# Rotation tables on a queue and semaphore of their own, the 1 MB load last, and GpSimd's work around the rotation reordered

**Trace summary.** How to read it: one execution, slowest core, us unless ns; L and a number is a source line. 1 busy time by engine, 2 the same in 40 slices (tenths; PEclk the granted TensorE clock), 3 DMA queues, 4 the chain that set the end, 5 groups by cost and what they waited for, 6 DMA issues and landing times.

```text
span 307.6 us, 4511 instructions; the slowest of 8 cores (302.5 to 307.6 us)
## 1 busy us (share of the span) xinstructions
PE 271.6 (88%) x1508; PEld 208.8 (68%) x1508; DVE 247.0 (80%) x619; ACT 158.8 (52%) x390; POOL 172.1 (56%) x115
## 2 busy tenths in 40 slices
PE   6459299899999899999989989989989989999953
PEld 5449277565656556788778778778768868788932
DVE  4859959799976464677898898898898898888885
ACT  1024257588796967464653653643643643553500
POOL 8437804603080085079848849849849849558910
PEclk9796859799999999999999999999999999999987
DMA  6830000001000010221021021021011002001000
GB/s 125 149 85 3 0 0 0 2 1 64 6 2 0 0 70 1 67 73 68 1 70 68 0 71 69 0 70 68 0 69 70 0 0 71 1 0 70 0 0 17
DMA packets 7638, 11.03 MB, mean 36 GB/s; under 512 B 2752, under 2 KB 5440, under 8 KB 7616
## 3 DMA queue, kind: packets, MB, share of 16 engines
q1 hardware_dynamic: 7616, 10.75, 12.0%
HBM read 10.62 MB, written 0.13 MB: 35 GB/s over the span
## 4 chain that ended last, share of the span: by engine, by line
PE 66%; DVE 23%; SPq 3%; DMA 3%; ACT 3%; issue 2%; DVEq 0%
PE psum L761 12%; PE psum L763 11%; PE psum L762 11%; PE psum L864 8%; PE psum L927 6%; PE psum L912 6%; PE psum L776 5%; DVE go L1182 3%; DVE v_f L1144 3%; DMA wo_s<-in_wo_t 3%; DVE acc L1144 3%; DVE ctx_lo L1199 2%; DVE m_pad L1171 2%; ACT q_t L572 2%; PE psum L825 2%
## 5 line engine op out<-in xcount | busy, mean ns | idle before, releaser
L586 ACT ACTIVATE prod<-psum,gates 128x128 f32<-128x128 f32 x192 | 54.9, 372 | 54.4 <-PE psum L763 54.4
L1144 DVE SCALAR_TENSOR_TENSOR v_f<-psum,gates,v_f 128x128 f32<-128x128 f32 x256 | 69.5, 342 | 6.5 <-PE psum L763 6.5
L761 PE MATMUL psum<-wv_hi,x_hi 128*128 128x512 f32 x128 | 56.7, 443 | 3.1 <-DVE den L1178 2.1
L763 PE MATMUL psum<-wv_lo,x_hi 128*128 128x512 f32 x128 | 50.4, 394 | 0.0
L762 PE MATMUL psum<-wv_hi,x_lo 128*128 128x512 f32 x128 | 50.3, 393 | 0.0
L1119 DVE TENSOR_REDUCE max_pad<-psum 128x1 f32<-128x1024 f32 x32 | 38.6, 1217 | 9.8 <-PE psum L776 9.4
L622 ACT ACTIVATE prob<-psum 128x512 f32<-128x512 f32 x64 | 34.6, 597 | 15.3 <-PE psum L927 15.0
L393 POOL TENSOR_TENSOR wv_lo<-raw_v,wv_hi 128x1024 fp32r<-128x1024 f32 x8 | 19.4, 2428 | 38.9 <-ACT wv_hi L552 29.6
L1142 DVE TENSOR_SCALAR v_f<-psum,gates 128x128 f32<-128x128 f32 x64 | 19.5, 346 | 24.2 <-PE psum L763 24.0
L1144 DVE SCALAR_TENSOR_TENSOR acc<-psum,go,acc 128x128 f32<-128x128 f32 x128 | 34.5, 342 | 2.4 <-PE psum L763 2.3
L423 POOL TENSOR_TENSOR part<-prod 128x768 f32<-128x768 f32 x16 | 29.5, 1842 | 11.8 <-ACT prod L586 11.8
(11 more groups left out here) (149 smaller groups left out, 527.1 us busy)
## 6 DMA issues: line engine op xcount, KB each, us to landing
raw_v<-in_wv SPq DMA_DIRECT2D x8, 512.0 KB, 3.3
raw_o<-in_wo SPq DMA_DIRECT2D x8, 512.0 KB, 3.2
wqk_s<-in_wqk SPq DMA_DIRECT2D x1, 1024.0 KB, 12.6
x_all<-in_x SPq DMA_DIRECT2D x2, 256.0 KB, 3.3
w_in_s<-in_w_in SPq DMA_DIRECT2D x1, 256.0 KB, 6.1
b_in_s<-in_b_in SPq DMA_DIRECT2D x1, 192.0 KB, 6.2
out<-acc SPq DMA_DIRECT2D x1, 128.0 KB, 1.8
bo_s<-in_bo SPq DMA_DIRECT2D x1, 64.0 KB, 8.7
```

The lines of the kernel that those rows point to most:

```text
L586: ins = act.activation(prod[:, t, e, :], bank[:, e * P:(e + 1) * P], ACT.Copy, scale=gates[:, col:col + 1])
L761: pe.matmul(bank, l_hi, r_hi, start=True, stop=False)
L763: return pe.matmul(bank, l_hi, r_lo, start=False, stop=True)
L1144: ins = dve.scalar_tensor_tensor(out=outs[side], in0=src, scalar=g, in1=outs[side], op0=ALU.mult, op1=ALU.add)
```

**Timings so far.**

| what | value |
|---|---|
| median of 3 runs | 309.03 us (308.95 to 309.73) |
| profiled execution: span of the slowest core, the time that it lists | 307.6 us |
| spans of the 8 cores in it | 302.5 to 307.6 us |
| TensorE matmul busy | 271.6 us, 88% of the span |
| VectorE busy | 247.0 us, 80% |
| ScalarE busy | 158.8 us, 52% |
| GpSimd busy | 172.1 us, 56% |
| the 1 MB load of wqk, from issue to landing | 12.6 us |
| the loads of cos and sin, each | 6.2 us |

**Reference program.**

```python
x  = L0_attn_x                                   # 2 x 1024 x 128, f32
xn = layernorm(x)
# first layer: 16 heads of 8, rotary positions
q, k, v = xn @ wq.T + bq, xn @ wk.T + bk, xn @ wv.T + bv
q, k = q * cos + rotate_half(q) * sin, k * cos + rotate_half(k) * sin
attn = softmax(q k^T / sqrt(8)) v @ wo.T + bo
# second layer: 8 heads of 128, 8 experts per head, the best 2 of them weighed by gates
q2, k2 = xn @ q_w, xn @ k_w                      # per head
v2  = sum_e gate_v[e] * (xn @ v_w[h, e])
ctx = softmax(q2 k2^T / sqrt(128)) v2
out = x + attn + sum_{h,e} gate_o[h, e] * (ctx @ o_w[h, e])
```

**Change tried.** The cosine table, the sine table and the input biases are issued from ScalarE's queue, ahead of its first work, and count on a semaphore of their own, for which the rotation on VectorE and GpSimd waits. On the first queue the other small loads now go ahead of the 1 MB load of wqk. GpSimd clears only the columns of the slots that nothing else writes (1 and 7 of 32 of qs, 7 of 32 of ks and the constant column), and it clears 23 of 32 columns of v_st, adds the output bias to x and centres the key weights after the cosine products instead of before them. VectorE waits for the other tables and for the biased x in its first gate step.

```diff
+USED = 1 + 3 * HD1
@@ sync
         sp.dma_start(w_in_s[:, :], w_in).then_inc(w_loaded, 16)
-        sp.dma_start(b_in_s[:, :], b_in.rearrange("(a n) -> a n", a=1).broadcast_to([P, 3 * P])).then_inc(tables_loaded, 16)
-        sp.dma_start(cos_s[:, :, :], cos.rearrange("(t p) e -> p t e", p=P)).then_inc(tables_loaded, 16)
-        sp.dma_start(sin_s[:, :, :], sin.rearrange("(t p) e -> p t e", p=P)).then_inc(tables_loaded, 16)
-        sp.dma_start(wqk_s[:, :, :], wqk.rearrange("h p n -> p h n")).then_inc(wqk_loaded, 16)
         sp.dma_start(rank_s[:, :], rank.rearrange("(a n) -> a n", a=1).broadcast_to([P, E2])).then_inc(tables_loaded, 16)
         sp.dma_start(bo_s[:, :], bo.rearrange("(a n) -> a n", a=1).broadcast_to([P, P])).then_inc(tables_loaded, 16)
         sp.dma_start(rs_b[:, :], rs.rearrange("(a n) -> a n", a=1).broadcast_to([P, 1])).then_inc(tables_loaded, 16)
         sp.dma_start(wo1_s[:, :], wo_t).then_inc(tables_loaded, 16)
+        sp.dma_start(wqk_s[:, :, :], wqk.rearrange("h p n -> p h n")).then_inc(wqk_loaded, 16)
@@ gpsimd
-        pool.memset(qs[:, :, :, :], 0.0)
-        link(pool.memset(ks[:, :, :, :], 0.0))
+        pool.memset(qs[:, :, :, 0:1], 0.0)
+        pool.memset(qs[:, :, :, USED:SLOT], 0.0)
+        pool.memset(ks[:, :, :, USED:SLOT], 0.0)
         pool.memset(ks[:, :, :, 0:1], -1.0).then_inc(blanks_made, 1)
-        link(pool.memset(v_st[:, :, :, :], 0.0))
-        pool.memset(v_st[:, :, :, HD1:HD1 + 1], 1.0)
         pool.memset(m_pad[:, :, :], 0.0)
         pool.memset(max_pad[:, :, :, :, :], 0.0).then_inc(blanks_made, 1)
@@
-        pool.wait_ge(tables_loaded, TABLES)
-        pool.tensor_tensor(acc[:, :, :], x_all[:, 0:NQ, :],
-                           bo_s[:, :].rearrange("p (a d) -> p a d", a=1).broadcast_to([P, NQ, D]), ALU.add).then_inc(xo_made, 1)
-        pool.wait_ge(wqk_loaded, 16)
-        k_w = wqk_s[:, :, P:2 * P]
-        pool.tensor_tensor(k_centred[:, :, :], k_w, k_w[:, :, 0:1].broadcast_to([P, H2, P]), ALU.subtract).then_inc(centred, 1)
+        pool.wait_ge(turns_loaded, TURNS)
         for c in range(2):
             ts = slice(c * NT // 2, (c + 1) * NT // 2)
             pool.wait_ge(k_biased, (c + 1) * NT // 4)
             pool.tensor_tensor(turn_a[...], tok[...], table(cos_s, ts), ALU.mult).then_inc(k_cos_made, 1)
+        pool.memset(v_st[:, :, :, HD1 + 1:SLOT], 0.0)
+        pool.memset(v_st[:, :, :, HD1:HD1 + 1], 1.0)
+        pool.wait_ge(tables_loaded, TABLES)
+        pool.tensor_tensor(acc[:, :, :], x_all[:, 0:NQ, :],
+                           bo_s[:, :].rearrange("p (a d) -> p a d", a=1).broadcast_to([P, NQ, D]), ALU.add).then_inc(xo_made, 1)
         pool.wait_ge(st_freed, ST_AT["in", NT - 2] + 1)
         pool.tensor_tensor(v_st[:, :, :, 0:HD1], tok[...], bias, ALU.add).then_inc(v_stack_made, 1)
+        pool.wait_ge(wqk_loaded, 16)
+        k_w = wqk_s[:, :, P:2 * P]
+        pool.tensor_tensor(k_centred[:, :, :], k_w, k_w[:, :, 0:1].broadcast_to([P, H2, P]), ALU.subtract).then_inc(centred, 1)
@@ scalar, ahead of all its work
+        act.dma_start(cos_s[:, :, :], cos.rearrange("(t p) e -> p t e", p=P)).then_inc(turns_loaded, 16)
+        act.dma_start(sin_s[:, :, :], sin.rearrange("(t p) e -> p t e", p=P)).then_inc(turns_loaded, 16)
+        act.dma_start(b_in_s[:, :], b_in.rearrange("(a n) -> a n", a=1).broadcast_to([P, 3 * P])).then_inc(turns_loaded, 16)
@@ vector
-        dve.wait_ge(tables_loaded, TABLES)
+        dve.wait_ge(turns_loaded, TURNS)
@@ gate_part
             if n == 0:
                 dve.wait_ge(ex_made, 1)
+                dve.wait_ge(tables_loaded, TABLES)
+                dve.wait_ge(xo_made, 1)
```

More of the change, by code:

```diff
@@ L268, in build @@
     x_loaded = [sem(f"x_loaded{k}") for k in range(2)]
-    w_loaded, tables_loaded, wqk_loaded = sem("w_loaded"), sem("tables_loaded"), sem("wqk_loaded")
+    w_loaded, turns_loaded, tables_loaded, wqk_loaded = (sem("w_loaded"), sem("turns_loaded"), sem("tables_loaded"),
+                                                         sem("wqk_loaded"))
     rv_loaded, ro_loaded, stored = sem("rv_loaded"), sem("ro_loaded"), sem("stored")
@@ L289, in build @@
     block = ctx.enter_context(nc.Block())
-    TABLES = 16 * 7
+    TURNS, TABLES = 16 * 3, 16 * 4
     @block.sync
```

**Outcome.** New time over old: 0.9751, so faster.

The changed kernel took 301.75 us (median of 4 runs, 301.05 to 301.81) against 309.31 us for the kernel before beside it; the ratio is 0.9751, with a 95% interval of 0.9734 to 0.9767. That is 7.6 us less. The profiled execution's slowest core spans 299.9 us (before: 307.6).

The account below looks back on a forecast made before the run. The serial front of normalising, projecting and rotating was taken to bind, TensorE most of what follows. Gains of 3.9, 3.3 and 1.7 (8.9 us), plus 1.6, less half a microsecond, made 10 us: 299.0 us, range 294.5 to 303.0.

Parts of the forecast that it names:

- Normalisation without GpSimd's clears beside it: Front of the kernel: with fewer clears, a 2.92 us VectorE scaling loses about 2.75 us, two neighbours 1.1: 3.9 us.
- The half microsecond allowed for a later x: Start of the kernel: loads now sharing the start may cost x half a microsecond, counted against the gain.
- The wait for tables: Bias and rotation stood until the last table at 19.42 us; projection ready near 16.1, so 3.3 us more goes.
- short packets as its danger: Slower case, chance 0.04: table packets delay x and weights 4 us, 5.7 us moved GpSimd work hits the chain; about 310.
- The sine product of the queries: Rotation on VectorE: a 1.98 us sine product under GpSimd's centring, its twin 0.28 us; 1.7 us gained.
- The later VectorE steps: VectorE after the rotation: steps fall beside other GpSimd steps, some short or only writing; 1.6 us more gain.

**Why the forecast of a faster kernel was right, and its size too large.**

The forecast was 299.0 us, a gain of 10 us; measured were 301.75 us, 7.6 us less than before.

**The cause.** The kernel is 7.6 us faster because the serial front, up to the first beat, is 7.8 us shorter, and it takes both halves of the change. The loads part alone (tables and bias on ScalarE's queue with a semaphore of their own, 1 MB load last) took 307.88 us, 1.7 us less than the 309.56 us of the kernel before beside it; the GpSimd part alone (fewer columns cleared, v_st's clear, bias and centring late) took 305.43 and 306.74 us, about 3.5 us less. The remaining 2 us or so come only with both: with the loads alone the full clears hold a normalisation step for 3.53 us, and the rotation starts only at 18.28 us, when the projection is ready; with GpSimd's part alone VectorE, early with the normalisation, waits 7.38 us for the output weight, the last load on the shared semaphore. No run separates the own semaphore, the second queue and the place of the 1 MB load.

**Normalisation without GpSimd's clears beside it, 3.9 us expected: right.** The step that took 2.92 us beside GpSimd's clear takes 0.17 us, and both halves are normalised 3.69 us earlier. The half microsecond allowed for a later x was right too: VectorE starts at 4.26 us instead of 3.71.

**The wait for tables, another 3.3 us expected: this step failed.** The forecast took the tables and the projection to be in place together, so that rotation would start near 12.2 us. It started at 16.11 us, 3.3 us earlier than before and not 7.2. On this core, the slowest, two loads were late. x's weights landed 9.6 us after their issue, where they had taken 6.1; TensorE waited for them, then ran the projection at a granted clock of 0.64 (11.4 to 16.2 us), and the first result, which the rotation needs, was there at 14.74 us. The rows show the projection and ScalarE's first move of a result:

```profile
11.39 4.77 PE L710 MATMUL psum<-w_in_s,xt 128*128 128x256 f32 x16 [2.09 <-DMA w_in_s<-in_w_in]
```

```profile
14.74 0.60 ACT L499 ACTIVATE tok<-psum 128x512 f32<-128x512 f32 x1 [4.95 <-PE psum L710]
```

That is 2.5 us of the miss. The other 1.3 us are the input bias: third on its new queue, it landed 14.17 us after its issue, at 16.08 us, where it had taken 6.2 us. On four other cores the projection was ready at 11.5 to 12.2 us, as forecast, and the bias alone held the rotation until 14.3 to 15.5 us. What held the bias was the 2048 packets of 32 bytes ahead of it: with the tables laid out in rows of 256 bytes it landed 7.1 to 9.9 us after its issue, and the rotation began at 11.6 to 12.7 us on seven of eight cores. The kernel's time fell by only 1 us, to 300.78 us in one run, since x's weights were late again on the eighth core, which began at 15.08 us. The forecast had named short packets as its danger, but for x and its weights and not for the bias behind them in the same queue, and had put half a microsecond into the sum. The Trainium skill ("DMA: Bandwidth & Descriptors", section "Why small descriptors are slow (HBM only)") names a fixed overhead for each packet and a fixed amount of metadata for each DMA operation as what makes small descriptors slow; the run with longer rows agrees in direction, with the bias landing after 7.2 us instead of 13.0 on core 0.

The second queue may not have been needed at all. Before the change the bias and both tables had landed by 9.6 us on every core (issued by 3.27 us, 4.7 to 6.4 us to landing); what the rotation waited for was the output weight, which counted on the same semaphore, was issued at 11.05 us behind the 1 MB load and landed at 19.42. With the loads left in their queue, the GpSimd part, and a semaphore for the bias and the tables alone, the rotation could start near 11.7 us, where VectorE began to wait with the GpSimd part alone; this is an estimate from those rows, and no run tested it.

**The sine product of the queries, 1.7 us expected: right.** It fell from 1.98 to 0.28 us once the centring was no longer beside it, and the gain between the rotation's start and the rotated queries is 1.70 us.

**The later VectorE steps, 1.6 us expected: right in kind, too small, and made of larger parts.** From the rotated queries to the first beat the gain grew by 2.8 us. Before the change the last sine product, the key sum and two key splits took 2.59, 2.27 and 4.68 us beside GpSimd's operations. After it they run beside the clear of v_st, in 0.41, 0.69 and twice 0.69 us, and the second key split ends 11.9 us earlier than before. Then part of it goes back: the four mask products of the queries now meet GpSimd's bias addition, centring and spread and take 6.99 us, where they had taken 1.13 us after it. VectorE takes its first maximum only behind them, and a third score product needs that maximum's buffer. So at the first maximum 8.3 us of 11.9 are left. With these four products on ScalarE the kernel took 298.25 us (median of three runs), 3.5 us less. Another 1.2 us goes between the key forms and the first beat: TensorE idles 3.86 us for that maximum, and from 34 to 39 us it is granted 0.50 of full speed, the 1.2 GHz level, so the first key forms take 1.91 us where 1.12 was measured at full clock, in the run with the products on ScalarE. Before the change the clock was at that level too, from 35.4 to 45.5 us, but mostly under the turns of the keys and the score products ahead of the key forms, which began at 44.03 us. The rows of the stretch after and of a part of the one before (stretch, length, busy us and count of TensorE, its weight loads, VectorE, ScalarE and GpSimd, granted clock, DMA share, GB/s):

```profile
34.00:39.00 5.00, 4.99 (x19) 4.61 (x20) 3.42 (x3) 0.60 (x1) 2.33 (x2) 0.50 0.00 0
```

```profile
39.50:45.50 6.00, 5.91 (x21) 5.11 (x22) 3.67 (x3) 3.35 (x6) 0.00 (x0) 0.50 0.00 0
```

**The sum.** At the rotation's start the forecast had 6.7 us in hand (3.9 and 3.3, less the half for x) and the rows show 3.3; the sine product gave the 1.7 expected, and the steps behind it 2.8 instead of 1.6. So the 3.4 us that the wait fell short are in part covered by 1.2 us of underestimate behind it, and that the total came as near as 2.4 us is in part luck.

**Who waits for whom.** In these traces a VectorE operation with two SBUF inputs waits for a GpSimd operation that has SBUF inputs (1.98 us under the centring), and does not wait for a clear (0.41 us beside v_st's). A VectorE scaling with one SBUF input waits for either: 2.92 us under a clear against 0.17 us without, 6.99 us for four under additions, centring and spread against 1.13 us without. The Trainium skill ("SBUF — State Buffer", section "SBUF: two separate sides") gives this as an exclusive lock on a pair of ports which the two engines share, held for a whole instruction, in which an operation of VectorE with two SBUF inputs collides only with a GpSimd operation that reads SBUF, and one that runs in a mode with two ports collides with any. The durations above agree, if the scalings run in such a mode.

**What to carry to other kernels.**

When work is moved on GpSimd, list what VectorE will do beside it in its new place, by kind: in these traces two-input steps beside clears were free, scalings were not, and both waited beside an addition. When a wait ends on the last of several loads, first look whether the loads that are really needed had landed long before; a semaphore of their own may be all that is missing. In these runs an earlier issue was worth only as much as the packets ahead in the queue allowed: look at packets and not only at bytes, and lay small tables out in one run per partition. Look also at what else shares the start, here x's weights. With eight cores take each core's landing, since the slowest sets the time.

**What the runs showed of the hardware.**

With three small loads moved to a second queue, the bias last of them, it was issued 0.4 us sooner and landed later after its issue (14.2 instead of 6.2 us on the slowest cores). x's weights came later too, though their place in the first queue was the same (6.7 to 9.6 us over the cores, 4.7 to 6.1 before). The spread between cores of one run is large: the bias landed 9.5 to 14.2 us after its issue in the changed kernel. The cores' spans follow the start of the rotation, from 293.9 us where it began at 11.80 us to 299.9 us where it began at 16.11.
